# Delta-rule attention's tail: norm, gate and output projection walked by heads instead of by slices and by batch

**Profile.** How to read it: one execution, slowest core, us unless ns; L and a number is a source line. 1 busy time by engine, 2 the same in 40 slices (tenths; PEclk the granted TensorE clock), 3 DMA queues, 4 the chain that set the end, 5 groups by cost and what they waited for, 6 DMA issues and landing times. The chain is left out here.

```text
span 2158.9 us, 19304 instructions
## 1 busy us (share of the span) xinstructions
PE 1540.5 (71%) x4898; PEld 910.3 (42%) x4902; DVE 1421.4 (66%) x2948; ACT 786.4 (36%) x1864; POOL 791.7 (37%) x1245
## 2 busy tenths in 40 slices
PE   6657877867677777776587778676787777538745
PEld 2235555643245555442355556432454554302222
DVE  4777677426757777347766775267577784479977
ACT  4533322246313222345332222364122222347533
POOL 1455354102345455104544551024445451006522
PEclk9879988888779888888799898887888898759986
DMA  3000000011100000011000000111000000200000
GB/s 116 32 20 1 1 1 1 1 39 39 39 0 1 1 1 1 20 39 39 20 1 1 1 1 1 39 39 39 0 1 1 1 1 1 73 0 0 0 0 20
DMA packets 11578, 34.05 MB, mean 16 GB/s; under 512 B 1864, under 2 KB 5328, under 8 KB 10448
## 3 DMA queue, kind: packets, MB, share of 16 engines
q1 hardware_dynamic: 11472, 32.84, 4.6%
HBM read 31.78 MB, written 1.05 MB: 15 GB/s over the span
## 5 line engine op out<-in xcount | busy, mean ns | idle before, releaser
L812 DVE SCALAR_TENSOR_TENSOR V<-V,vec 128x512 f32<-128x512 f32 x288 | 269.5, 949 | 105.2 <-ACT V L647 93.5
L382 PE MATMUL psum<-xT,wall 128*128 128x512 f32 x512 | 261.9, 658 | 72.5 <-ACT V L647 48.4
L423 PE MATMUL psum<-KQ,K 128*128 128x256 f32 x640 | 297.4, 584 | 3.4 <-ACT scr L674 1.9
L482 PE MATMUL psum<-scr,VT 128*128 128x128 f32 (+3 forms) x768 | 208.3, 386 | 79.4 <-issue 35.2
L935 DVE TENSOR_TENSOR RP<-RP,psum 128x128 f32<-128x128 f32 (+3 forms) x312 | 114.7, 403 | 142.2 <-PE psum L482 140.2
L423 PEld LDWEIGHTS psum<-KQ,K 128*128 128x128 f32 x640 | 165.9, 287 | 85.0 <-ACT scr L674 32.1
L382 PEld LDWEIGHTS psum<-xT,wall 128*128 128x128 f32 x512 | 102.5, 207 | 216.7 <-issue 104.3
L482 PEld LDWEIGHTS psum<-scr,VT 128*128 128x128 f32 x768 | 130.4, 222 | 140.0 <-issue 92.6
L448 PE MATMUL psum<-cst,V 128*128 128x128 f32 x320 | 90.1, 313 | 116.0 <-DVE V L983 57.6
L685 ACT COPY VT<-psum 128x128 f32<-128x128 f32 x320 | 78.9, 270 | 244.1 <-PE psum L448 243.3
L1113 POOL TENSOR_TENSOR scr<-K,KQ 128x192 f32<-128x192 f32 (+2 forms) x192 | 116.7, 634 | 80.8 <-DVE RP L830 64.6
(11 more groups left out here) (224 smaller groups left out, 3141.5 us busy)
## 6 DMA issues: line engine op xcount, KB each, us to landing
wall<-in_wall SPq DMA_DIRECT2D x32, 512.0 KB, 3.7
wall<-in_wg SPq DMA_DIRECT2D x4, 1024.0 KB, 4.8
wall<-in_wo SPq DMA_DIRECT2D x4, 1024.0 KB, 4.8
x<-in_x SPq DMA_DIRECT2D x1, 1024.0 KB, 6.1
V<-in_xT SPq DMA_DIRECT2D x1, 1024.0 KB, 7.7
f_w<-in_w1T SPq DMA_DIRECT2D x1, 1024.0 KB, 6.7
f_w<-in_w2T SPq DMA_DIRECT2D x1, 1024.0 KB, 8.8
f_w<-in_w3T SPq DMA_DIRECT2D x1, 1024.0 KB, 11.2
```

The costliest lines, as they stand in the source:

```text
L382: mm = pe.matmul(PJ[j % 4][:, :], wall[:, hl % HALF, mat, kt, :], xc[:, kt, :], start=(kt == 0), stop=(kt == KT - 1))
L423: pe.matmul(out, kk, qq, start=True, stop=True).then_inc(q["gram_done"], 1)
L482: pe.matmul(out, VT[:, s % RV, :], rhs, start=True, stop=True, skip_group_check=True)\
L812: ins = dve.scalar_tensor_tensor(out=cv[i % 2], in0=raw[i % 2][:, B * k:B * k + CW], scalar=vec[:, g, hl, TAPS * mat + k:TAPS * mat + k + ...
```

**Old kernel.**

| what | value |
|---|---|
| median of three runs | 2159.51 us (2155.29 to 2163.4) |
| the profiled execution | 2161.0 us, span 2158.9 us, mean granted clock 0.849 |
| PE busy | 1540.5 us (71%) |
| DVE busy | 1421.4 us (66%) |
| ACT busy | 786.4 us (36%) |
| POOL busy | 791.7 us (37%) |
| output projection (L596), PE | 67.9 us busy, 54.1 us idle before it for DVE L1017 |

**Reference program.**

```python
def step(St, inp):
    kt, qt, vt, at, bt = inp
    Sk = jnp.einsum('bhij,bhj->bhi', St, kt)
    err = Sk - vt
    Sn = at[..., None] * St - (bt[..., None] * err)[..., None] * kt[:, :, None, :]
    ot = jnp.einsum('bhij,bhj->bhi', Sn, qt)
    return (Sn, ot)
_, outs = jax.lax.scan(step, S0, ...)
out = outs.transpose(1, 0, 2, 3)
mu = out.mean(-1, keepdims=True)
var = out.var(-1, keepdims=True)
o = (out - mu) * jax.lax.rsqrt(var + 1e-05) * ln_g + ln_b
g = jax.nn.sigmoid(x @ Wg.T).reshape(Bb, Ss, H, DV)
o = (o * g).reshape(Bb, Ss, H * DV)
return o @ Wo.T
```

**Patch.** The variances, the scaling and the gating go over heads (`pairs(RP[:, 1], i)`) in place of contiguous slices of 16 tokens. PE issues a gate product ahead of each of the first six variances, and the last two after the variances; the gates use eight different places in PSUM. ACT does the squares and logarithms first, then the exponentials, then the sigmoids of the gates. DVE scales all eight heads and then gates them one by one. The output projection has the heads outside and the sequences inside, accumulating into banks 4 to 7. PE waits for `y_added` only after the next round's projections. In chunk 0 the last decays of `V` come behind the products of the last outputs (`shift_outputs`, `weigh_outputs`), and the first transposes of the keys no longer wait for `o_ready` and `v_ready`.

```diff
@@ -296,6 +296,10 @@
     PJ = bank[0:4]
     GQ, GM, TR, RR = c.ps[:, 0:640], bank[2:4], bank[4:6], bank[6:8]
 
+    def gate_bank(hl):
+
+        return bank[(4 + hl) if hl < 4 else (2, 3, 0, 1)[hl - 4]]
+
     def out_bank(n):
 
         return TR[(STEP[(8 * n + 12, 4, 0)] + 1) % 2] if n + 1 < N8 else GM[0]
@@ -370,8 +374,7 @@
         wait = waiter(pe, r)
         xc = xT[:, :, CW * ch:CW * ch + CW]
 
-        wait("ln_ready", 0)
-        wait("y_added", 0)
+        wait("gate_ready", 0)
         for j in range(NJ):
             hl, mat = item_of(j)
             if j >= 4:
@@ -389,6 +392,7 @@
                                beta[0:3 * BC, CW * ch:CW * ch + CW], start=True, stop=True)
             mm.then_inc(q["proj_done"], 1)
         wait("proj_taken", NJ)
+        wait("y_added", 0)
         wait("kq_ready", HG)
         wait("silu_done", 3 * HG)
 
@@ -540,10 +544,9 @@
                         merge(s0 + i)
         out(N8 - 1)
         wait("merged", len(STEPS))
-        wait("o_ready", N8)
-
-        if ch == 0:
-            wait("v_ready", N8)
+        if ch:
+            wait("o_ready", N8)
+        else:
 
             def turn_keys(i):
                 if i >= 2:
@@ -553,6 +556,9 @@
                 mm.then_inc(q["kt_done"], 1)
                 if i >= 2:
                     wait("vt_out", i - 1)
+                elif i == 0:
+                    wait("o_ready", N8)
+                    wait("v_ready", N8)
                 for k in range(4):
                     mm = pe.transpose(bank[2 + i % 2][:, P * k:P * k + P], V[:, :, 4 * i + k], ident)
                 mm.then_inc(q["vt_done"], 1)
@@ -574,28 +580,35 @@
             wait("st_out", QUADS)
 
         pe.wait_ge(s_wg, 16 * (r + 1))
-        for hl in range(HG):
-            if hl >= 2:
-                wait("gate_ready", hl - 1)
+
+        def gate(hl):
+
+            if hl >= 6:
+                wait("ln_ready", 8)
             for kt in range(KT):
-                mm = pe.matmul(RR[hl % 2][:, :], wg[:, hl, kt, :], xc[:, kt, :], start=(kt == 0), stop=(kt == KT - 1))
+                mm = pe.matmul(gate_bank(hl)[:, :], wg[:, hl, kt, :], xc[:, kt, :], start=(kt == 0), stop=(kt == KT - 1))
             mm.then_inc(q["gate_done"], 1)
 
-        for i in range(8):
+        for i in range(HG):
+            if i < 6:
+                gate(i)
             wait("squared", i + 1)
             if i >= 2:
                 wait("ln_ready", i - 1)
             pe.matmul(bank[i % 2][:, :], ones, sq[i % 2], start=True, stop=True).then_inc(q["var_done"], 1)
+        gate(6)
+        gate(7)
 
         pe.wait_ge(s_wo, 16 * (r + 1))
-        wait("norm_ready", 8)
-        for b_ in range(B):
-            if b_ >= 2:
-                wait("y_added", b_ - 1)
-            for hl in range(HG):
-                mm = pe.matmul(bank[2 + b_ % 2][:, 0:HID], RP[:, 1, :, hl * B + b_],
-                               wo[:, hl, :], start=(hl == 0), stop=(hl == HG - 1))
-            mm.then_inc(q["y_done"], 1)
+        for hl in range(HG):
+            wait("norm_ready", hl + 1)
+            for b_ in range(B):
+                if hl == 0:
+                    wait("gate_ready", b_ + 1)
+                mm = pe.matmul(bank[4 + b_][:, 0:HID], RP[:, 1, :, hl * B + b_],
+                               wo[:, hl, :], start=(hl == 0), stop=(hl == HG - 1), skip_group_check=True)
+                if hl == HG - 1:
+                    mm.then_inc(q["y_done"], 1)
 
     def act_prog(act):
         act.wait_ge(s_in, 16 * NIN)
@@ -747,24 +760,23 @@
                 act.copy(ST[:, 4 * i:4 * i + 4, :].rearrange("p b i -> p (b i)"), RR[i % 2][:, :])\
                    .then_inc(q["st_out"], 1)
 
-        for hl in range(HG):
-            wait("gate_done", hl + 1)
-            act.activation(pairs(K[:, :, :], hl), tokens(RR[hl % 2][:, :]), ACT.Sigmoid).then_inc(q["gate_ready"], 1)
-
         wait("o_ready", N8)
-        for i in range(8 + 1):
-            if i < 8:
+        for i in range(HG + 1):
+            if i < HG:
                 if i >= 2:
                     wait("var_done", i - 1)
-                act.activation(sq[i % 2], Of[:, 512 * i:512 * i + 512], ACT.Square).then_inc(q["squared"], 1)
+                act.activation(tokens(sq[i % 2]), pairs(RP[:, 1], i), ACT.Square).then_inc(q["squared"], 1)
             if i:
                 wait("var_done", i)
                 act.activation(sd[:, 512 * (i - 1):512 * i], bank[(i - 1) % 2][:, :], ACT.Ln, bias=c.eps5)\
                    .then_inc(q["ln_ready"], 1)
-        wait("ln_ready", 8)
-        for i in range(8):
+        wait("ln_ready", HG)
+        for i in range(HG):
             l = sd[:, 512 * i:512 * i + 512]
             act.activation(l, l, ACT.Exp, scale=-0.5).then_inc(q["std_ready"], 1)
+        for hl in range(HG):
+            wait("gate_done", hl + 1)
+            act.activation(pairs(K[:, :, :], hl), tokens(gate_bank(hl)[:, :]), ACT.Sigmoid).then_inc(q["gate_ready"], 1)
 
     def state_place(i):
 
@@ -976,8 +988,13 @@
                 ins = dve.tensor_tensor(V[:, mid - 8:mid - 4, :], V4[:, :, :],
                                         tot[4][:, 2 * n + 1:2 * n + 2, :].broadcast_to([P, 4, NB]), ALU.mult)
                 m = 8
+                if mid == CH:
+                    step(ins)
+                    shift_outputs(n)
+                    weigh_outputs(n)
                 while mid % (2 * m) == 0:
-                    step(ins)
+                    if m > 8 or mid < CH:
+                        step(ins)
                     done()
                     reg = V[:, mid - 2 * m:mid - m, :]
                     ins = dve.tensor_tensor(reg, reg, tot[m][:, mid // m - 1:mid // m, :]
@@ -991,8 +1008,9 @@
                 for i in range(groups(m)):
                     take(STEP[(mid, m, 0)] + i, first=in_halves(m))
 
-        shift_outputs(N8 - 1)
-        weigh_outputs(N8 - 1)
+        if ch:
+            shift_outputs(N8 - 1)
+            weigh_outputs(N8 - 1)
 
         if ch == 0:
             wait("out_done", N8)
@@ -1004,29 +1022,29 @@
 
         def scale(i):
 
-            o_ = Of[:, 512 * i:512 * i + 512]
+            o_ = pairs(RP[:, 1], i)
             wait("std_ready", i + 1)
-            wait("squared", 8)
-            dve.scalar_tensor_tensor(out=o_, in0=o_, scalar=lnv[:, 0:1], in1=sd[:, 512 * i:512 * i + 512],
+            wait("squared", i + 1)
+            dve.scalar_tensor_tensor(out=o_, in0=o_, scalar=lnv[:, 0:1], in1=tokens(sd[:, 512 * i:512 * i + 512]),
                                      op0=ALU.mult, op1=ALU.mult).then_inc(q["scaled"], 1)
 
         def gate(i):
-            o_ = Of[:, 512 * i:512 * i + 512]
+
+            o_ = pairs(RP[:, 1], i)
             wait("scaled", i + 1)
-            wait("gate_ready", HG)
-            dve.scalar_tensor_tensor(out=o_, in0=o_, scalar=lnv[:, 1:2], in1=Kf[:, 512 * i:512 * i + 512],
+            wait("gate_ready", i + 1)
+            dve.scalar_tensor_tensor(out=o_, in0=o_, scalar=lnv[:, 1:2], in1=pairs(K[:, :, :], i),
                                      op0=ALU.add, op1=ALU.mult).then_inc(q["norm_ready"], 1)
-        for i in range(8):
+        for i in range(HG):
             scale(i)
-            if i:
-                gate(i - 1)
-        gate(7)
+        for i in range(HG):
+            gate(i)
         dve.wait_ge(c.s_tok, 16)
         for b_ in range(B):
             yt = yacc[:, NC * b_ + ch, :]
             wait("y_done", b_ + 1)
             wait("y_added", 0)
-            dve.tensor_tensor(yt, yt, bank[2 + b_ % 2][:, 0:HID], ALU.add).then_inc(q["y_added"], 1)
+            dve.tensor_tensor(yt, yt, bank[4 + b_][:, 0:HID], ALU.add).then_inc(q["y_added"], 1)
         wait("y_added", B)
 
     def pool_prog(pool):
```

**Predicted.** The prediction took each round's end as a chain of stages one behind the other, run four times. 2159.5 - 45 - 4 - 1.5 gave about 2109; it predicted 2110 us, 2098 to 2126.

**Outcome.** Faster: a run takes 2.5% less time than it did.

| kernel | median of 4 runs | ratio to the kernel before |
|---|---|---|
| before | 2158.72 us (2155.29 to 2163.4) | 1 |
| after | 2106.17 us (2101.91 to 2107.61) | 0.9752, 95% interval 0.9728 to 0.9775 |

The change makes the kernel 52.6 us faster. The profiled spans are 2158.9 and 2104.5 us, 54.4 apart.

What follows compares the result with a forecast made beforehand.

Steps and rivals of the forecast that it cites:

- The mechanism of the tail: End of each round: gate products run between variances, and the output projection starts with head 0; about 11 us gained.
- the tails with the dropped wait: Four round ends, 45 us, plus 1.5 us for PE no longer waiting for output sums before the next round.
- the later decays: First and third round: value decays run beside the last outputs' products, value transposes start 2 us earlier; 4 us in all.
- The tail: Round's end counted from the last outputs: last logarithm near 19 us, projection from 27.4 to 44.5, against 55.7 before.
- the projection's own length: Output projection on PE: needs a head every 2.1 us, gets one every 0.67, so its 16.9 us run through.
- 45 us for four tails: Round ends, from gate products to output projection: about 11 us go in each round, 45 in four.
- 0.5 us a round for the dropped wait and the ready sigmoid table: Start of the next round: PE skips waiting for output sums, ACT already has its sigmoid table; 1.5 us subtracted.
- The ways to the other side: What could spoil the gain: projection at half clock, or slower DVE operands; chance of same 0.03, of slower 0.02.
- A projection at half clock throughout: Strongest risk, output projection by heads: each round would take 17 us more, the time would be near 2177 us.
- Operands in runs of four elements: Risk on DVE: operands no longer contiguous; twice their time would add about 6 us a round at most.
- ACT's table loads: Round's end on ACT: a load of 1.28 us before the exponentials, another before the sigmoids, first sigmoid at about 26.6.

**Why the prediction was right, and where it was off.**

It forecast 2110 us in a range from 2098 to 2126, and the kernel took 2106.17, after 2158.72. The mechanism of the tail is right. That the sum came so near is in part luck: of the forecast's 50.5 us, the tails with the dropped wait were put 3.3 us too low (46.5 against 49.8 measured) and the later decays 2.4 too high (4 against 1.6), and the remaining 3.0 of the span's 54.4 us lie in stretches that the change doesn't touch.

**Main cause.** The output projection no longer waits for all the work of DVE. Before, sixteen DVE operations of about 0.67 us stood between the exponentials and a projection of 17 us, and PE was idle for 13.5 us in each of four rounds. With only this changed (squares, scaling, gating and projection by heads, everything else as before) the kernel took 2120.42 us, 0.9817 of before, with tails 7.7 to 9.9 us shorter. With only the other part changed (gate products between the variances, sigmoids last) it took 2143.82 us, 0.9924, with tails 3.4 to 4.0 us shorter. The whole change gave 0.9752. Counted in the four tails, the order by heads is worth 35.7 us alone and 34.8 on top of the other part, and the other part 15.0 alone and 14.1 on top of the order by heads. The order by heads has two halves. With the whole change except that the projection again waited for all eight heads the kernel took 2120.09 us, 14 more, with 17.8 more in the tails: that is the projection's early start. The other 17.0 us of the tails are what this kernel gains over the one with the other part alone, mostly because each gating follows its own sigmoid, while in the other kernel it waits for all eight (2.2 us of the 17.0 are the wait dropped between rounds).

**The tail, forecast as 44.5 us from the first gate product to the end of the projection** (its terms, 27.4 and 16.9, make 44.3). It took 43.0 to 43.8 us to the next round's first product in the first three rounds, and 44.4 to the end of the projection in the fourth. Stage by stage the forecast holds: last logarithm after about 19 us (18.8), first sigmoid done at 26.6 (26.4), projection started at 27.4 (27.3). The only term that moves is the projection's own length, for which about the 16.84 us of before were carried over: it was 16.7, 15.9, 16.7 and 17.2 us in the four rounds, and 17.3, 16.8, 17.3 and 16.5 before. Its 64 products are the same work in all eight; what differs is how long its start is slow. Before, in the second round, PE had stood idle for 13.5 us and the next 6.1 us had a granted clock of 0.59; after the change it was idle for 4.7 us, and only the first 3 us of the projection had 0.51, the rest 1.00. A level of 0.50 is 1.2 GHz and 1.00 is 2.4 GHz, so 0.59 is a mix of both. In the lines below the first number behind the window is its length in us, then comes PE's busy time, and the granted clock is the third number from the end. From before, and then after:

```profile
931.40:937.50 6.10, 6.10 (x17) 5.08 (x18) 0.00 (x0) 0.00 (x0) 0.00 (x0) 0.59 0.00 0
937.50:948.20 10.70, 10.70 (x49) 10.44 (x48) 1.27 (x3) 0.00 (x0) 0.00 (x0) 1.00 0.00 0
```

```profile
906.05:909.00 2.95, 2.95 (x7) 0.51 0.00 0
909.00:913.00 4.00, 4.00 (x19) 1.00 0.00 0
913.00:921.70 8.70, 8.70 (x41) 1.00 0.00 0
```

A shorter idle time doesn't always give a shorter slow start. In the fourth round after the change PE was idle for the same 4.7 us, and the projection had 0.50 in its first 3 us and 0.57 in the next 3; before the change, after 13.5 us idle, it had 0.50 and 0.78 there. In the kernel with the order by heads alone PE was idle for 4.9 us and the next 5.2 us had 0.50. Over the seven kernels PE was idle for 4.7 to 13.5 us in front of 28 such projections, and they took 15.8 to 17.4 us, with the shortest and the longest both behind 4.7 to 4.9 us. So nothing shows that the change made the projection itself shorter.

**45 us for four tails.** The traces show 49.8. Of these, 46.1 are the earlier last logarithm and the earlier start of the projection, 11.5 a round; 2.2 are the wait dropped at the end of three rounds, which the forecast counted apart; and 1.5 are the projection's own length, which is luck. The step is right, its size a little low.

**0.5 us a round for the dropped wait and the ready sigmoid table.** The wait is gone: PE used to start the next round 0.56 us after its last product and now starts it at once; that brought 0.7 us a round. The table load at the round's start is gone too, but brought nothing: from the first projection of the second round to its first gate product it took 415.25 us, against 415.26 before.

**4 us for the later decays: this step failed.** It took for granted that transposes of the values 2 us sooner (2.2 measured) mean gate products as much sooner. Only 0.8 us arrived in each of two rounds, since PE, idle for 2.16 us while the decays ended, then ran at a granted clock of 0.58 for 3.9 us. With twelve transposes that nobody reads put into that wait the clock stayed at 1.00 and the stretch from the first decay operation to the first gate product went from 25.86 to 24.51 us, 2.1 less than the 26.64 before the change, which is the forecast's 2 us. The Trainium skill, page "TensorE: Matmul & The Clock Gate", section "Part 1: The HAM clock gate", says that "the default state is throttled, and activity releases the throttle"; this pair of traces agrees, 0.58 without the added products and 1.00 with them.

**The ways to the other side.** A projection at half clock throughout didn't come: only its start was slow, as before. Operands in runs of four elements cost DVE nothing: eight scalings took 5.39 us, 0.67 each, the pace of the contiguous ones before; a square took 0.62 us in both kernels.

**ACT's table loads.** The sum took 1.28 us for one, and in the trace after the change the load before the exponentials starts at 897.62 and the first exponential at 898.92, 1.30 us later. The Trainium skill, page "ScalarE: Activation LUTs", section "What ACT_TABLE_LOAD costs", has the same 1283 ns for the load, but about 2.66 us with a drain. Here the logarithm before the load ends at 897.61 and no drain shows, so the trace decides: this switch cost 1.3 us.

**What to carry to other kernels.**

Where a long accumulation waits for a set of elementwise results, order both by the reduced index (here heads outside, one PSUM bank for each output block), so that the first partial products start after the first result; the elementwise work then runs beside them. Work that becomes ready early (here the gate products) fills an engine's waits, but what depends on it must not end up in the open behind a longer queue: alone, that part gave back half of its 7 us. Price an earlier start on PE with the clock that it will find: a short idle time in front can take back over half of what the earlier start brought (here 1.4 of 2.2 us).

**What the runs showed that was not expected.**

Stretches that no edit touched differ by several us from execution to execution. From the first projection of the fourth round to its first gate product it took 415.99 us before and after, but 411.94 in the kernel whose projection waits for all heads, and 419.41 in the one with the twelve added transposes. Of the 4.1 us between the first two values, 3.6 lie in three blocks of the recurrence; two of them, with 2.8 us, in windows of after and then of the other kernel, with the same work in each pair:

```profile
1540.49:1566.13 25.64, 20.07 (x67) 12.78 (x65) 19.12 (x39) 9.38 (x39) 11.74 (x20) 0.87 0.00 0
1566.13:1580.64 14.51, 12.40 (x39) 8.75 (x40) 10.44 (x34) 2.73 (x11) 6.76 (x14) 0.76 0.01 2
```

```profile
1549.39:1573.45 24.06, 18.85 (x67) 12.12 (x65) 18.68 (x40) 9.22 (x39) 11.96 (x20) 0.94 0.00 0
1573.45:1586.70 13.25, 11.15 (x39) 8.05 (x40) 10.43 (x33) 2.73 (x11) 6.77 (x14) 0.87 0.01 2
```

The longer ones have the lower granted clock (0.87 and 0.76 against 0.94 and 0.87); the third block took 17.0 us against 16.2 at about the same clock (0.82 and 0.81), so the clock doesn't show as the cause there. What makes the clock fall in one execution and not in the other stays open. For terms of 1 or 2 us the stretch itself, between two events of one trace, says more here than the median of the whole kernel.
